# Graph network kernel: node rows first in the head, x and h kept in SBUF, index work spread between the node steps

## The diff under test

The head's parts are put in another order. All of x (seven loads, in groups of one, two and four steps) and all of h have room in SBUF, so no load or eviction waits for a buffer of them. The turn of step n+1 is put ahead of the projection of step n, with two buffers for the turned x; the projections are packed three blocks to a bank of PSUM, in three banks, each released by itself. The index work is cut into parts that stand between the node steps, on TensorE and VectorE, in two banks of their own. The accumulator is cleared by GpSimd at the head's start. The seven steps are written out instead of looped.

```diff
@@ -398,19 +398,20 @@
...
-        xs, xt = sb("xs", [P, 2, NODE_STEP, P]), sb("xt", [P, NODE_STEP, P])
-        hrow = sb("hrow", [P, 2, NODE_STEP, HW])
+        xs, xt = sb("xs", [P, BLOCKS, P]), sb("xt", [P, 2, NODE_STEP, P])
+        hrow = sb("hrow", [P, BLOCKS, HW])
...
-        w_in, i_in, f_in = (sem(n) for n in ("w_in", "i_in", "f_in"))
-        x_in, h_out = [sem(f"x_in{k}") for k in range(2)], [sem(f"h_out{k}") for k in range(2)]
+        X_PARTS = [(0, 1), (1, 3), (3, NODE_ITERS)]
+        w_in, i_in, f_in, h_out = (sem(n) for n in ("w_in", "i_in", "f_in", "h_out"))
+        x_in = [sem(f"x_in{k}") for k in range(len(X_PARTS))]
...
@@ -419,6 +420,9 @@
...
+        S, PACK = NODE_STEP, 3
+        PACKS = -(-S // PACK)
+        H0, TURNED = 2, (5, 7)
...
             @block.sync
@@ -426,183 +430,197 @@
                 sp.dma_start(wn[:, :], m.W_node).then_inc(w_in, 16)
                 sp.dma_start(we[:, :], m.W_edge).then_inc(w_in, 16)
                 sp.dma_start(av[:, :], m.attn).then_inc(w_in, 16)
+                xv = m.x.rearrange("(b p) f -> p b f", p=P)
+                hv = m.H.rearrange("(b p) f -> p b f", p=P)
+                def load_x(k):
+                    for n in range(*X_PARTS[k]):
+                        sp.dma_start(xs[:, S * n:S * (n + 1), :], xv[:, S * n:S * (n + 1), :]).then_inc(x_in[k], 16)
                 def load_indices(edges):
+                    for w, a in ((1, edges.src), (0, edges.dst)):
+                        sp.dma_start(ii[:, w, 0:SUPERS, :], a[0:FULL_EDGES].rearrange("(q r e) -> r q e", r=SUPER, e=P)).then_inc(i_in, 16)
+                        sp.dma_start(ii[0:CHUNKS, w, SUPERS, :], a[FULL_EDGES:].rearrange("(r e) -> r e", e=P)).then_inc(i_in, 16)
                     with nc.allow_non_contiguous_dma(reason="first edge of each tile"):
                         sp.dma_start(first_t[0:1, :], edges.dst.rearrange("(t e) -> e t", e=P)[0:1, :]).then_inc(f_in, 16)
...
+                load_x(0)
                 from_edges(sp, m, load_indices)
...
-                for k in range(2):
-                    sp.dma_start(xs[:, k, :, :], xv[:, NODE_STEP * k:NODE_STEP * (k + 1), :]).then_inc(x_in[k], 16)
...
+                load_x(1)
+                load_x(2)
                 for n in range(NODE_ITERS):
...
-                for k in range(2):
...
+                    sp.wait_ge(h_ready, PACKS * (n + 1))
+                    sp.dma_start(hv[:, S * n:S * (n + 1), :], hrow[:, S * n:S * (n + 1), :]).then_inc(h_out, 16)
+                sp.wait_ge(h_out, 16 * NODE_ITERS)
+            @block.gpsimd
+            def _(pool):
+                nc.gpsimd.memset(m.acc_flat[:, :], 0.0)
             @block.vector
             def _(dve):
+                v = nc.vector
                 link = Chain(dve, chain)
...
                 dve.wait_ge(m.c_in, 16)
...
                 dve.wait_ge(w_in, 48)
                 for w in range(3):
...
                 last.then_inc(amask_ready, 1)
...
                 dve.wait_ge(pe_w, 1)
...
+                link(v.tensor_copy(wedge[:, :], bank[6][:, 256:256 + HEADS]))
                 for half in range(2):
...
+                def node_rows(n):
+                    for c in range(PACKS):
+                        lo, w = S * n + PACK * c, min(PACK, S - PACK * c)
+                        dve.wait_ge(h_psum, PACKS * n + c + 1)
+                        hp = bank[H0 + c][:, 0:PACK * (HW + HEADS)].rearrange("p (s f) -> p s f", s=PACK)
+                        v.tensor_copy(hrow[:, lo:lo + w, :], hp[:, 0:w, 0:HW])
+                        v.tensor_copy(m.sdst[:, lo:lo + w, 0:HEADS], hp[:, 0:w, HW:HW + HEADS]).then_inc(h_ready, 1)
+                def columns(w, cols):
+                    dve.wait_ge(pe_i, 2 - w)
                     for q in range(SUPERS + 1):
-                        n = w * (SUPERS + 1) + q
-                        here, from_bank = cols[:, q * SUPER:min((q + 1) * SUPER, TILES)], bank[n // 4][:, n % 4 * P:n % 4 * P + min(SUPER, TILES - q * SUPER)]
+                        here = cols[:, q * SUPER:min((q + 1) * SUPER, TILES)]
+                        from_bank = bank[TURNED[q // 4]][:, q % 4 * P:q % 4 * P + min(SUPER, TILES - q * SUPER)]
                         if q < SUPERS:
                             here = here.rearrange("p (h j c) -> p h c j", h=PER, c=CHUNKS)
                             from_bank = from_bank.rearrange("p (h c j) -> p h c j", h=PER, c=CHUNKS)
...
-                last.then_inc(idx_done, 1)
...
+                    last.then_inc(idx_done, 1)
+                node_rows(0)
+                dve.wait_ge(i_in, 64)
...
+                node_rows(1)
+                columns(1, m.srcT)
                 dve.wait_ge(idx_done, 1)
...
+                node_rows(2)
+                dve.wait_ge(f_in, 16)
...
+                node_rows(3)
+                columns(0, m.dstT)
...
+                node_rows(4)
                 dve.wait_ge(pe_f, 1)
                 half = TILES // 2
                 for w in range(2):
...
                     link(last)
...
+                node_rows(5)
                 dve.wait_ge(pe_c, 1)
-                link(nc.vector.tensor_copy(crow[0:1, 0, :], bank[7][0:1, 0:RES]))
...
+                link(v.tensor_copy(crow[0:1, 0, :], bank[6][0:1, 0:RES]))
...
+                                       ALU.mult, ALU.add).then_inc(base_ready, 1)
+                node_rows(6)
                 bv = block_f[0:1, :].rearrange("p (w u) -> p u w", u=QUAD)
...
                 for u in range(QUAD - 2, -1, -1):
...
                 dve.wait_ge(pe_b, 1)
                 for w in range(2):
-                    last = nc.vector.tensor_copy(m.baseB[:, w * STEPS // 2:(w + 1) * STEPS // 2], bank[6 + w][:, 0:STEPS // 2])
+                    last = v.tensor_copy(m.baseB[:, w * STEPS // 2:(w + 1) * STEPS // 2], bank[TURNED[w]][:, 0:STEPS // 2])
                 link(last)
-                nc.vector.memset(m.acc_flat[:, :], 0.0)
...
-                def node_rows(i, k):
...
-                        dve.wait_ge(h_out[k], 16 * i)
...
-                pairs(dve, NODE_ITERS, node_rows)
             @block.scalar
             def _(act):
-                def copy_xt(i, k):
...
-                        act.wait_ge(h_psum, g)
...
-                pairs(act, NODE_ITERS, copy_xt)
+                for n in range(NODE_ITERS):
+                    act.wait_ge(xt_psum, n + 1)
+                    if n >= 2:
+                        act.wait_ge(h_psum, PACKS * (n - 1))
+                    nc.scalar.copy(xt[:, n % 2, 0:4, :], bank[0][:, :].rearrange("p (s f) -> p s f", s=4))
+                    nc.scalar.copy(xt[:, n % 2, 4:7, :], bank[1][:, 0:3 * P].rearrange("p (s f) -> p s f", s=3)).then_inc(xt_ready, 1)
             @block.tensor
             def _(pe):
+                def turn(n):
+                    if n == NODE_ITERS:
+                        return
+                    for k, (lo, hi) in enumerate(X_PARTS):
+                        if n == lo:
+                            pe.wait_ge(x_in[k], 16 * (hi - lo))
+                    if n:
+                        pe.wait_ge(xt_ready, n)
+                    for u in range(S):
+                        last = nc.tensor.transpose(bank[u // 4][:, u % 4 * P:(u % 4 + 1) * P], xs[:, S * n + u, :], ident)
+                    last.then_inc(xt_psum, 1)
+                def project(n):
+                    turn(n + 1)
+                    pe.wait_ge(xt_ready, n + 1)
+                    for c in range(PACKS):
+                        if n:
+                            pe.wait_ge(h_ready, PACKS * (n - 1) + c + 1)
+                        for u in range(PACK * c, min(PACK * (c + 1), S)):
+                            at = (u - PACK * c) * (HW + HEADS)
+                            last = nc.tensor.matmul(bank[H0 + c][:, at:at + HW + HEADS], xt[:, n % 2, u, :], waug[:, :], start=True, stop=True)
+                        last.then_inc(h_psum, 1)
+                def columns(w):
+                    for q in range(SUPERS + 1):
+                        k = SUPER if q < SUPERS else CHUNKS
+                        last = nc.tensor.transpose(bank[TURNED[q // 4]][:, q % 4 * P:q % 4 * P + k], ff[0:k, w, q, :], C[0:k, C_ID:C_ID + k])
+                    last.then_inc(pe_i, 1)
                 pe.wait_ge(amask_ready, 1)
                 pe.wait_ge(chain, 1)
                 nc.tensor.transpose(bank[6][:, 0:P], wn[:, :], ident)
                 nc.tensor.matmul(bank[6][:, FEAT:FEAT + 2 * HEADS], wn[:, :], amask[:, 0:2, :].rearrange("p a h -> p (a h)"), start=True, stop=True)
                 nc.tensor.matmul(bank[6][:, 256:256 + HEADS], wrep[:, :, :].rearrange("p a i -> p (a i)"), amask[:, 2, :], start=True, stop=True).then_inc(pe_w, 1)
+                turn(0)
+                pe.wait_ge(waug_ready, 1)
+                project(0)
                 pe.wait_ge(ff_ready, 1)
...
+                columns(1)
+                project(1)
+                project(2)
+                pe.wait_ge(idx_done, 1)
```

(105 more changed lines are left out.)

34 lines of the change are left out of this document (14 added, 20 removed).

## What the kernel has to compute

```python
h = (x @ W_node.T).reshape(n, 8, 16)
score = leaky_relu(s_node_src[src] + s_node_dst[dst] + s_edge)   # s_*: h and edge features times attention vectors
exp_s = exp(score - max(segment_max(score, dst), 0)[dst])
out = elu(segment_sum(h[src] * (exp_s / (segment_sum(exp_s, dst)[dst] + 1e-9)), dst))
x1 = layernorm(x + out)
y = segment_sum(x1[src] * edge_attr_128, dst) + segment_sum(x1[dst] * edge_attr_128, src)
result = layernorm(x1 + y)
```

## Baseline

| | |
|---|---|
| time, median of 3 runs | 3603.36 us (3598.51 to 3614.43) |
| the profiled execution's own time | 3607.91 us |
| its span in the profile | 3606.0 us |
| busy: TensorE, VectorE, ScalarE, GpSimd | 1925.3, 1959.8, 1021.7, 2424.4 us |
| mean granted TensorE clock | 0.674 |
| head: first weight load issued | at 10.19 us |
| head: last eviction of h ends | at 84.4 us |
| next stage: first VectorE operation, first gather on GpSimd | at 87.97 us, at 89.00 us |
| clear of the accumulator (128 x 6664 floats) on VectorE | 5.61 us, at 40.38 |
| projections (14 passes): the slowest and the fastest | 3.73 us, 1.98 us |

### Its profile

How to read it: one execution, slowest core, us unless ns; L and a number is a source line. 1 busy time by engine, 2 the same in 40 slices (tenths; PEclk the granted TensorE clock), 3 DMA queues, 4 the chain that set the end, 5 groups by cost and what they waited for, 6 DMA issues and landing times. The chain is left out here.

```text
span 3606.0 us, 51751 instructions
## 1 busy us (share of the span) xinstructions
PE 1925.3 (53%) x9969; PEld 1767.9 (49%) x9970; DVE 1959.8 (54%) x4937; ACT 1021.7 (28%) x2896; POOL 2424.4 (67%) x2502
## 2 busy tenths in 40 slices
PE   4177777777777761433334333322555555565652
PEld 3176777677777651322323222222555545555552
DVE  3966676766666565222222222223666766666675
ACT  0144444444444442000000000001333333333341
POOL 0777776766666301777777777777777777777772
PEclk8567666766666665666655666665877777767776
DMA  3333333333333105666656566565666565665653
GB/s 91 70 70 71 69 66 64 68 66 64 66 65 61 40 23 144 176 168 154 168 155 163 162 156 169 159 126 147 161 166 161 155 172 151 169 159 151 175 135 86
DMA packets 693439, 436.55 MB, mean 121 GB/s; under 512 B 187156, under 2 KB 651310, under 8 KB 693166
## 3 DMA queue, kind: packets, MB, share of 16 engines
q1 hardware_dynamic: 610578, 258.30, 30.4%
q0 software_dynamic: 79872, 173.96, 17.9%
q10 hardware_dynamic: 2716, 1.37, 0.1%
HBM read 355.41 MB, written 77.99 MB: 120 GB/s over the span
## 5 line engine op out<-in xcount | busy, mean ns | idle before, releaser
L780 POOL DMA_INDIRECT ring<-h_rows,src_idx x784 | 759.0, 968 | 307.5 <-issue 231.8
L1583 POOL DMA_INDIRECT rows_by_src<-cross,idx_s x784 | 759.3, 968 | 266.1 <-issue 229.5
L1767 POOL DMA_INDIRECT got_rows<-x_rows,src_idx x784 | 765.6, 976 | 244.5 <-issue 235.9
L1682 PE MATMUL bank<-acc_odd,OT_s 128*128 x1664 | 373.2, 392 | 681.2 <-issue 611.2
L1682 PEld LDWEIGHTS bank<-acc_odd,OT_s 128*128 128x128 f32 x1664 | 321.6, 274 | 732.9 <-issue 726.4
L1860 PE MATMUL bank<-got_rows,O_c 128*128 128x128 f32 x1664 | 352.8, 379 | 491.2 <-DVE got_rows L1835 467.5
L1860 PEld LDWEIGHTS bank<-got_rows,O_c 128*128 128x128 f32 x1664 | 307.5, 277 | 532.1 <-DVE got_rows L1835 463.4
L1825 DVE TENSOR_TENSOR acc<-acc,bank 128x128 f32 x1664 | 463.6, 287 | 179.7 <-issue 118.4
L1659 DVE TENSOR_TENSOR cross<-ea_s,bank 128x512 f32<-128x512 f32 x208 | 143.0, 688 | 740.4 <-DMA rows_by_src<-cross,idx_s 696.7
L1779 ACT ACTIVATE OS_c<-const,nrel_c 128x128 f32<-128x128 f32 x832 | 263.3, 387 | 710.7 <-DVE nrel_c L1798 710.7
L1187 PEld LDWEIGHTS bank<-sdst,OT_b 128*128 128x128 f32 x1664 | 300.9, 267 | 187.7 <-issue 185.1
(11 more groups left out here) (278 smaller groups left out, 2250.3 us busy)
## 6 DMA issues: line engine op xcount, KB each, us to landing
srow<-rows_by_src SPq DMA_DIRECT2D x98, 576.0 KB
dstR<-in_dst SPq DMA_DIRECT2D x98, 512.0 KB, 8.4
ea_s<-in_ea SPq DMA_DIRECT2D x98, 512.0 KB, 11.8
ea_c<-in_ea SPq DMA_DIRECT2D x98, 512.0 KB
ring<-h_rows,src_idx POOLq DMA_INDIRECT x784
rows_by_src<-cross,idx_s POOLq DMA_INDIRECT x784, 2.3
got_rows<-x_rows,src_idx POOLq DMA_INDIRECT x784
ef<-in_ea SPq DMA_DIRECT2D x49, 128.0 KB, 3.2
```

Of the source, the lines that this page charges most:

```text
L780: nc.gpsimd.indirect_dma_start(ring[:, x % RING, s, :], None, m.H, bass.IndirectOffsetOnAxis(ap=at, axis=0)).then_inc(rows_in[x % RING], 16)
L1583: nc.gpsimd.indirect_dma_start(m.S, bass.IndirectOffsetOnAxis(ap=at, axis=0), cross[:, k, s, :], None).then_inc(put[k][q], 16)
L1682: last = nc.tensor.matmul(bank[q][:, u * P:(u + 1) * P], OT[:, k, QUAD * q + u, :], m.x1[:, bass.ds(blocks[u], 1), :].rearrange("p b f -> ...
L1767: nc.gpsimd.indirect_dma_start(got_rows[:, k, s, :], None, m.X1, bass.IndirectOffsetOnAxis(ap=at, axis=0)).then_inc(got[k][q], 16)
```

## Timing with the edit

Run time went down by 0.71%.

The changed kernel takes 3572.24 us (median of 6 runs, 3569.78 to 3578.62), against 3601.34 us for the kernel before in 6 runs (3587.18 to 3614.43). The ratio is 0.9929, with a 95% interval of 0.9903 to 0.9955: by the ratio some 25.6 us less (16 to 35), by the medians 29. The profiled execution took 3573.24 us, its span is 3571.5 us.

What follows compares the result with a forecast made beforehand. TensorE was taken to bound the new head: start at 17 us, 48 us of work plus gaps, head end 72 instead of 88, saving 16 us; full-clock stretches add 1 to 5; 3604 less 18 is 3586 us, range 3574 to 3600.

Steps and rivals of the forecast that it cites:

- The end of the head moves the end of the kernel: Gathers of h rows on GpSimd cannot start before the head ends, so head savings shorten the kernel one for one.
- TensorE's 48 us: TensorE's work in the new head: 7 turns, 7 projections and the index passes, at slow durations, 48 us.
- stretches at the full clock: Some TensorE passes in the head at full clock, as one projection of 1.98 us, adding 1 to 5 us of saving.
- The gaps: TensorE's waits in the new head: 1.6 us for a copy, 2 for the float cast, 2 for the destination columns.
- the first copy: In the new head, a gap of 1.6 us on TensorE.
- VectorE's cast of the indices to floats: In the new head, a 2 us gap on TensorE for the float cast behind the first eviction.
- the turned destination indices: In the new head, a 2 us gap on TensorE for the destination columns behind step 3.
- forecast 17: TensorE's start in the head: first x load issued near 12 us, 4 to 5 us from issue to its turn.
- The clear on GpSimd: In the head, VectorE's clear of 5.61 us leaves for GpSimd, needing some 7 us of its idle time.
- The way to slower that was named: Queued x loads, then h stores, delay TensorE; head ends at 92 us, kernel 3608; slower by over 0.5%: chance 0.04.

## Looking back

### Why the prediction had the direction right and the size too small

**The end of the head moves the end of the kernel: held.** The prediction let the gathers on GpSimd, and so all that follows, start when the head ends. The head became 25.3 us shorter; the ratio of 0.9929 is 25.6 us, with an interval of some 16 to 35, and the medians differ by 29. The difference between these is no effect that could be told from the spread of the next stage, 1291.7 to 1306.2 us.

**The step that failed is TensorE's 48 us.** The prediction summed TensorE's work in the new head "by its slow durations", 7 turns of 1.75 us, 7 projections of 3.4 to 3.7 us and index passes of 3.45, 2.84, 3.14 and 0.3 us, and allowed 1 to 5 us back for stretches at the full clock. Measured, the turns took 9.8 us in all, the projections 16.5 and the index passes 6.7: 33 us, 15 less. TensorE was the limit, as forecast: this work and 10.5 us of waits fill the 42 us from 17.2 to 59.2, as passes overlap a little. The waits were 4.9 us longer than forecast (below), so two errors of opposite sign met, and the head ended at 62.7 us instead of 72. The kernel took 3572.2 us instead of 3586, 1.8 us below the lower end of the range, 3574; the ratio of 0.9929, put to the 3603.4 us from which the prediction started, gives 3577.8. The slow durations were read as the price of the work, but the same passes run at two rates: a projection took 1.88 us in three steps of the changed kernel and up to 3.23 in others.

**The main cause is the room for all of x and h, which took the loads out of the steps' way and let TensorE keep its full rate.** Before the change, the load of x for a step started only when the step two back had been evicted. With that room alone put into the kernel before (and its seven steps written out), the head ended at 75.7 us instead of 88.0 and the kernel took 3589.5 us, ratio 0.9960 (0.9944 to 0.9976). From 52 to 64 us TensorE was then granted 1.00, its full 2.4 GHz, and projected in 1.96 us; the kernel before got 0.57 from 52 to 66 us and projected in 3.7. Of the 12.4 us only 2.3 are the waits for loads themselves. In steps 2 to 6 the projections took 9.8 us instead of 16.5 and the turns 4.7 instead of 7.2, which makes some 9. That this is no matter of the one profiled execution is shown by the times: the ratio's interval is 9 to 20 us, well above 2.3. The other way round, the changed kernel with each load of x held back until the step two back had been evicted ended its head at 85.3 us and took 3600.4 us, ratio 1.0005.

The waits for loads are easy to overlook, as they come to only 2.3 us in the trace of before: a step at the half rate lasts 6.7 us, and that nearly hides a load. The kernel before with only the clear of the accumulator moved to GpSimd shows the other side. There some steps ran at the full rate, met their loads sooner and waited 8.2 us for them in all; the three projections behind such a wait took 3.4 to 3.7 us, step 0's 3.73, the other three 1.95 to 1.98, and the kernel's time stayed as it was (ratio 1.0001). So a faster step gained nothing while its load was gated. The Trainium skill ("TensorE: Matmul & The Clock Gate", HAM oscillation) describes this shape: bursts of matmuls with a wait for a DMA between them, each of which starts at the lower clock. That run agrees with it behind two of its three load waits, where the turn took 1.75 us; behind the third the turn still took 0.98, and the slow passes came after it. Not settled is what brings the half rate on: the kernel before stayed at a granted 0.50 from 56 to 76 us with load waits of at most 0.3 us, and the same wait of 1.85 us for VectorE was followed by 0.50 in the changed kernel and by 1.00 in the one with its clear on VectorE. Shown is that the full rate came back with the room; the step by which the gated loads keep it away is argued.

**The rest of the head's 25.3 us.** The split is that of head ends, of one profiled execution each; by their times, kernels that differ by one of these parts other than the room cannot be told apart. The room alone gives 12.4 (88.0 to 75.7). With the room, the packed banks and the clear on GpSimd, the index work still first and each turn right before its projection, the head ended at 70.7: 4.9 more. Most of that, by the traces, is the wait of 2.56 us behind the clear on VectorE and the slow projection after it: step 1 is done 4.0 us earlier without them. The turn ahead takes 6.8 us off that (to 63.9), and spreading the index work between the steps the last 1.2 (to 62.7). At its slow durations, the prediction's sum had most of its saving from overlaps of this kind. This order of adding matters: with index work spread, the turn ahead was worth 4.0 us (66.8 to 62.7), since it also made step 0 wait 5.5 us for the second x load.

**The gaps.** Forecast were 1.6 us for the first copy, and 2 us each for VectorE's cast of the indices to floats and for the turned destination indices. Measured: 5.47 us until the second x load had landed, 1.85 and 3.13. So the waits were 4.9 us longer than forecast. TensorE started its first turn at 17.2 us, forecast 17, which is luck: the forecast let it wait for the x load, but what held it was the weight pass behind VectorE's late masks. With the clear on VectorE the first turn did wait for its load and started at 15.5 us.

**The clear on GpSimd.** Forecast: some 7 us of idle time, at no cost. It took 5.65 us, as long as on VectorE, and it was not free: VectorE's three masks took 3.07 us instead of 0.50 beside it, so that the first weight pass on TensorE started at 16.2 us. With the clear on VectorE, in its wait for the first projection, that pass started at 13.9 us, and the head ended at 58.8 us. The earlier start is not what gave the 3.9 us: the second x load held the second turn until 23.8 us, 0.6 earlier than in the changed kernel. The larger part came from passes at the full rate, such as the next turn and projection, 0.98 and 1.88 us instead of 1.76 and 2.70; why they kept it there is open. The kernel's time, 3576.9 us, shows none of the 3.9 us.

**The way to slower that was named, loads queued behind one another,** came in part: one wait of 5.47 us at step 1, none at the fourth turn.

### What to carry to other kernels

Where a load's start hangs on the eviction of an earlier step, look first at how TensorE's passes of one shape differ in length: a shape that takes both 1.96 and 3.73 us runs at two rates, and a sum made of the slow ones overstates the work where the change lets the fast rate come back. Parts of such a change are not additive: a turn ahead was worth 4 to 7 us with all of x in SBUF, while with loads gated on evictions the same order waited 24.7 us for x and the kernel gave its whole gain back. Spreading small work between the steps was worth 1.2 us of the head once the steps could run at 2.5 us instead of 6.7; take one part away at a time before crediting the one that looks largest.

### What the runs showed of the hardware

- A clear of 128 x 6664 floats took 5.65 us on GpSimd and 5.61 on VectorE. While GpSimd did it, a copy of 128 x 128 floats on VectorE took 2.73 us instead of 0.22. It was held rather than slowed: in all six runs with the clear on GpSimd, VectorE's three masks ended 0.04 to 0.05 us after the clear's end and the copy 0.11 to 0.12 us after it, while a memset of 1 x 832 (0.75 us) and an operation on 128 x 1 (0.08 us) took as long during the clear as without it. The Trainium skill ("GPSIMD Engine Reference", Specifications) says that the two engines share their interfaces to SBUF, with contention for VectorE instructions in a two-port mode or with two inputs in SBUF. The rows show the contention; which of the two kinds the masks and the copy are, no run shows.
- With all of x in SBUF, a wait of 1.06 us for the copy in each step left TensorE at its full rate (1.96 to 1.98 us for a projection, step after step); after waits of 2.45 to 2.93 us for a load the projection took 3.41 to 3.73 us. The length of the wait does not settle it: behind 1.85 us the granted clock was 0.50 in the changed kernel (31.7 to 33.5 us) and 1.00 with its clear on VectorE (29 to 36 us).
- Passes can be slow where the granted clock reads 1.00: a turn took 1.76 us in the kernel before, at 37.7 us, and 1.73 in the changed one, at 24.4, where others took 0.93. There the clock column alone misleads; the length of passes of one shape shows the rate.
- The unchanged stage of attention and norm varied by 14.5 us (1291.7 to 1306.2) over nine profiled executions, one of each kernel.
